# Two Sturm sweeps in place of three, with an interpolated eigenvalue and a 15-stage WY inversion

### What does this kernel compute?

```python
# first layer
deg = jnp.sum(A, axis=0) + jnp.sum(A, axis=1) - jnp.diagonal(A)
L_norm = d_inv_sqrt[:, None] * (jnp.diag(deg) - A) * d_inv_sqrt[None, :]
_, U = jnp.linalg.eigh(L_norm)
agg = jnp.einsum('mn,bnd->bmd', U.T, features)
h = jax.nn.relu(agg @ W1 + b1)
out = h @ W2 + b2
return jnp.einsum('nm,bmd->bnd', U, out)
# around it: h = relu(layernorm(x)); x = x + first(h, adj); h = relu(layernorm(x)); x = x + second(h, adj)
```

### What does the change do?

The widths become 64 and 128: the third sweep goes, and with it 8 of 24 chunks. In the second sweep the 32 points of a cell now include both its ends (the step is divided by 31), all points of a lane share one power-of-two scale, and the end polynomial `m4` is kept; the eigenvalue is placed in its last cell by the linear interpolation of `m4` between the two points around the crossing. The WY inversion must fit the 16 chunks that are left: its stages 4 to 9 now hold both the update of `RT` from the squaring before and the next squaring, and the weight transposes move from the even chunks 2 to 16 to each of the chunks 1 to 8.

```diff
-    WIDTH = (64, 128, 64)
+    WIDTH = (64, 128)
+    WY_LAST = 2 * NCH * SWEEPS - 1
+    SQUARINGS = 7
...
-                elif i == 21:
+                elif i == WY_LAST:
                     pool.wait_ge(act, 30)
                     g.tensor_tensor(QTp[:]...
...
-                elif 3 <= i <= 16:
-                    if i % 2 == 1:
-                        act.wait_ge(S["wy_pool"], 4)
-                        evac(Pm, 1); evac(PmT, 2)
-                    else:
-                        evac(RT, 3)
+                elif i == 3:
+                    act.wait_ge(S["wy_pool"], 4)
+                    evac(Pm, 1); evac(PmT, 2)
+                elif i <= 9:
+                    evac(RT, 3); evac(Pm, 1); evac(PmT, 2)
+                elif i == 10:
+                    evac(RT, 3)
...
-                    if n == 20:
+                    if n == 14:
                         act.wait_ge(S["pre_ready"], 1)
...
-                    if n % 2 == 0 and 2 <= n <= 16:
-                        m = n // 2 - 1
+                    if 1 <= n <= 8:
+                        m = n - 1
...
-                    r = (i - 3) // 2
-                    if i % 2 == 1:
-                        pe.wait_ge(act, 4 + 3 * r)
-                        mm256(1, PmT, Pm)
-                        mm256(2, Pm, PmT).then_inc(me, 1)
-                    else:
-                        pe.wait_ge(act, 6 + 3 * r)
-                        if r == 0:
-                            pe.wait_ge(pool, 4)
-                        mm256(3, Pm, RT, plus=(RT,)).then_inc(me, 1)
+                elif i <= 2 + SQUARINGS:
+                    r = i - 3
+                    pe.wait_ge(act, 4 + 3 * max(r - 1, 0) + 2 * min(r, 1))
+                    if r == 1:
+                        pe.wait_ge(pool, 4)
+                    if r:
+                        mm256(3, Pm, RT, plus=(RT,))
+                    mm256(1, PmT, Pm)
+                    mm256(2, Pm, PmT).then_inc(me, 1)
+                elif i == 10:
+                    pe.wait_ge(act, 24)
+                    mm256(3, Pm, RT, plus=(RT,)).then_inc(me, 1)
...
-                    step = step / f
+                    step = step / (f - 1)
...
+                            for i in range(2):
+                                mark(ts(by_lanes(pr[:, i, 0:w].bitcast(I32)), pm[:, i, f // 2:w:f].bitcast(I32).unsqueeze(2).to_broadcast([P, LANES, f]),
+                                        -1, 0x7F000000, ALU.mult, ALU.add))
...
-                    link(tt(junk3[:, :, 0:f], total.rearrange("p (q i) -> p q i", q=LANES), tau_col[:]..., ALU.is_lt))
-                    link(v.tensor_reduce(cnt[:], junk3[:, :, 0:f], AX.X, ALU.add))
+                    link(tt(under, by_lanes(total), tau_col[:].unsqueeze(2).to_broadcast([P, LANES, f]), ALU.is_lt))
+                    mark(tt(crossing, under[:, :, 0:f - 1], under[:, :, 1:f], ALU.subtract))
+                    mark(v.tensor_reduce(cnt[:], under, AX.X, ALU.add))
+                    tt(ends_p[:, 0, :, 0:f - 1], crossing, by_q[:, :, 0:f - 1], ALU.mult)
+                    mark(tt(ends_p[:, 1, :, 0:f - 1], crossing, by_q[:, :, 1:f], ALU.mult))
+                    mark(ts(cnt[:], cnt[:], -1.0, 0.0, ALU.add, ALU.max))
+                    link(v.tensor_reduce(size[:], ends_p[:, :, :, 0:f - 1], AX.X, ALU.add, apply_absolute_value=True))
+                    link(stt(out=frac[:], in0=size[:, 0], scalar=TINY, in1=size[:, 1], op0=ALU.add, op1=ALU.add))
+                    link(v.reciprocal(frac[:], frac[:]))
+                    link(tt(frac[:], frac[:], size[:, 0], ALU.mult))
+                    link(tt(cnt[:], cnt[:], frac[:], ALU.add))
...
-                ins = ts(lamj[rows, :], lo[rows, o:LANES:2], 0.5 * step, bnd[rows, 2:3], ALU.add, ALU.mult)
+                ins = ts(lamj[rows, :], lo[rows, o:LANES:2], bnd[rows, 2:3], None, ALU.mult)
```

More of the change, by code:

```diff
@@ L143, in gnn_kernel @@
         cnt = sb("cnt", [P, LANES]); lo = sb("lo", [P, LANES]); junk3 = RC[:].rearrange("p n j -> p (n j)")[:, 2 * PTS:2 * PTS + 64 * LANES].rearrange("p (q w) -> p q w", w=64); lamj = sb("lamj", [P, 2])
+        size = sb("size", [P, 2, LANES]); frac = sb("frac", [P, LANES])
+        rc_flat = RC[:].rearrange("p n j -> p (n j)")
         dl4, q4, r4, gam, delta, aa, bb, zl, zr = (o_rows[:, i:j] for i, j in (
@@ L372, in _ @@
             g.tensor_tensor(gate_b[:], gate_in[:, 0], gate_in[:, 1], ALU.add).then_inc(S["biases"], 1)
-            for i in range(1, 22):
+            for i in range(1, WY_LAST + 1):
                 wy(i)
-                if i in (2 * NCH, 4 * NCH):
+                if i % (2 * NCH) == 0:
                     s = i // (2 * NCH)
@@ L508, in wy @@
             def wy(i):
-                if 1 <= i <= 21:
-                    act.wait_ge(S["wy_pe"], i)
+                act.wait_ge(S["wy_pe"], i)
                 if i == 1:
@@ L514, in wy @@
                     evac(PmT, 1)
-                elif 3 <= i <= 16:
-                    if i % 2 == 1:
-                        act.wait_ge(S["wy_pool"], 4)
-                        evac(Pm, 1); evac(PmT, 2)
-                    else:
-                        evac(RT, 3)
-                elif i == 17:
+                elif i == 3:
[5 more added lines that the diff above has]
+                    evac(RT, 3)
+                elif i == 11:
                     evac(Rm, 1, -1.0)
-                elif i == 18:
+                elif i == 12:
                     evac(Yn, 2)
-                elif i == 19:
+                elif i == 13:
                     evac(RT, 1)
-                elif i == 20:
+                elif i == 14:
                     evac(RVT, 2)
-                elif i == 21:
+                elif i == 15:
                     evac(QT, 1, -1.0)
@@ L547, in _ @@
                             a(sgn[:, :, 0], unit_row.unsqueeze(1).to_broadcast([P, 2, PTS]), ACT.Copy).then_inc(S["sgn_carry"], 1)
-                    if 1 <= n <= 21:
+                    if n >= 1:
                         wy(n)
-                    if n == 20:
+                    if n == 14:
                         act.wait_ge(S["pre_ready"], 1)
@@ L734, in wy @@
                     tr256(1, Pm).then_inc(me, 1)
-                elif i <= 16:
-                    r = (i - 3) // 2
-                    if i % 2 == 1:
-                        pe.wait_ge(act, 4 + 3 * r)
-                        mm256(1, PmT, Pm)
-                        mm256(2, Pm, PmT).then_inc(me, 1)
-                    else:
-                        pe.wait_ge(act, 6 + 3 * r)
-                        if r == 0:
-                            pe.wait_ge(pool, 4)
-                        mm256(3, Pm, RT, plus=(RT,)).then_inc(me, 1)
-                elif i == 17:
+                elif i <= 2 + SQUARINGS:
[10 more added lines that the diff above has]
+                    mm256(3, Pm, RT, plus=(RT,)).then_inc(me, 1)
+                elif i == 11:
                     pe.wait_ge(act, 25)
                     tr256(1, RT).then_inc(me, 1)
-                elif i == 18:
+                elif i == 12:
                     pe.wait_ge(act, 26)
                     mm256(2, MT, Rm, plus=(ident, ident)).then_inc(me, 1)
-                elif i == 19:
+                elif i == 13:
                     pe.wait_ge(act, 27)
                     mm256(1, Yn, RT).then_inc(me, 1)
-                elif i == 20:
+                elif i == 14:
                     pe.wait_ge(act, 28)
                     mm256(2, RT, VT).then_inc(me, 1)
-                elif i == 21:
+                elif i == 15:
                     pe.wait_ge(act, 29)
@@ L1170, in changes, with by_lanes @@
                 tt(chg[:, :, o:o + 8, 0:w], sgn[:, :, o + 1:o + 9, 0:w], sgn[:, :, o:o + 8, 0:w], ALU.mult).then_inc(S["chg_ready"], 1)
+            def by_lanes(t):
+                return t.rearrange("p (q i) -> p q i", q=LANES)
             def pair(j, w):
@@ L1240, in _ @@
                         dve.wait_ge(S["dve_link"], scale)
-                        mark(ts(pr[:, :, 0:w].bitcast(I32), pm[:, :, 0:w].bitcast(I32), -1, 0x7F000000, ALU.mult, ALU.add))
+                        if s == 0:
+                            mark(ts(pr[:, :, 0:w].bitcast(I32), pm[:, :, 0:w].bitcast(I32), -1, 0x7F000000, ALU.mult, ALU.add))
+                        else:
+                            for i in range(2):
+                                mark(ts(by_lanes(pr[:, i, 0:w].bitcast(I32)), pm[:, i, f // 2:w:f].bitcast(I32).unsqueeze(2).to_broadcast([P, LANES, f]),
+                                        -1, 0x7F000000, ALU.mult, ALU.add))
                         scale = n_link[0]
@@ L1288, in _ @@
                 else:
-                    link(tt(junk3[:, :, 0:f], total.rearrange("p (q i) -> p q i", q=LANES), tau_col[:].unsqueeze(2).to_broadcast([P, LANES, f]), ALU.is_lt))
-                    link(v.tensor_reduce(cnt[:], junk3[:, :, 0:f], AX.X, ALU.add))
-                link(ts(cnt[:], cnt[:], -1.0, 0.0, ALU.add, ALU.max))
+                    by_q = by_lanes(m4)
```

(19 more changed lines are left out.)

### What did one profiled run look like?

One profiled execution on the slowest core, in us unless ns is written; L12 is line 12 of the kernel. 1 busy time (PEld: TensorE's weight loads), 2 busy tenths in 40 slices (PEclk: granted clock), 3 DMA queues, 4 the chain that ended last, 5 costly groups with the idle time before them and its releaser, 6 DMA issues.

```text
span 1552.5 us, 25400 instructions
## 1 busy us (share of the span) xinstructions
PE 1246.1 (80%) x5862; PEld 1006.8 (65%) x5862; DVE 1231.8 (79%) x6134; ACT 680.9 (44%) x2428; POOL 356.8 (23%) x1884
## 2 busy tenths in 40 slices
PE   5888888999986667777455665466999999999998
PEld 4666677777764555555334343264778789999997
DVE  7999999988888888888899999996772355555555
ACT  2333333344443444322132543341334587968676
POOL 5233333333345555555300000002000011010100
PEclk9999999999999999999988787787999999999999
DMA  6000000000000000000000000000000000000001
GB/s 177 1 1 1 1 1 1 1 1 1 2 1 1 1 1 1 1 1 1 1 1 0 1 1 0 1 1 1 1 1 1 1 1 1 1 1 28 1 29 55
DMA packets 23404, 12.65 MB, mean 8 GB/s; under 512 B 5075, under 2 KB 22230, under 8 KB 23254
## 3 DMA queue, kind: packets, MB, share of 16 engines
q1 hardware_dynamic: 23254, 11.03, 2.6%
HBM read 6.83 MB, written 4.19 MB: 7 GB/s over the span
## 4 chain that ended last, share of the span: by engine, by line
DVE 56%; PE 32%; issue 9%; ACT 2%; DVEq 1%; DMA 0%; POOL 0%; POOLq 0%
PE bank L888 8%; DVE A L1127 5%; PE bank L890 5%; PE bank L897 4%; DVE RC L1210 4%; DVE O L1218 4%; DVE junk L1060 3%; DVE zc L1121 3%; DVE pa L1206 3%; DVE wk L1111 3%; DVE O L1214 3%; DVE pc L1084 3%; PE pair L888 3%; DVE gqn L1098 2%; DVE A L1117 2%
## 5 line engine op out<-in xcount | busy, mean ns | idle before, releaser
L494 ACT ACTIVATE ncp<-pc,RC 128x2 f32<-128x2 f32 (+1 forms) x254 | 75.0, 295 | 305.6 <-DVE RC L1087 305.6
L715 PE MATMUL bank<-O,y 128*128 128x2 f32 x510 | 142.4, 349 | 65.2 <-DVE y L1060 59.6
L700 PE MATMUL bank<-ident,O 128*128 128x128 f32 x382 | 148.2, 457 | 51.4 <-DVE O L1104 38.2
L645 ACT ACTIVATE H<-bank,gate_b 128x128 f32<-128x128 f32 (+2 forms) x468 | 166.9, 466 | 50.9 <-PE bank L890 37.9
L715 PEld LDWEIGHTS bank<-O,y 128*128 128x128 f32 x510 | 127.8, 311 | 77.6 <-issue 72.0
L700 PEld LDWEIGHTS bank<-ident,O 128*128 128x128 f32 x382 | 60.1, 198 | 139.6 <-DVE O L1104 139.6
L723 PE MATMUL pair<-ident,pc 128*128 128x128 f32 x381 | 145.4, 451 | 4.5 <-DVE pc L1084 1.1
L888 PE MATMUL bank<-O,WlT 128*128 128x128 f32 (+1 forms) x672 | 144.9, 327 | 4.6 <-DVE O L1486 2.8
L323 POOL TENSOR_TENSOR ym<-y,below 128x2 f32<-128x2 f32 (+1 forms) x254 | 49.1, 193 | 351.2 <-DVE y L1070 250.3
L1117 DVE SCALAR_TENSOR_TENSOR A<-pair,cx,A 128x254 f32<-128x254 f32 (+63 forms) x380 | 121.6, 320 | 0.4 <-issue 0.2
L888 PEld LDWEIGHTS bank<-O,WlT 128*128 128x128 f32 x672 | 110.8, 191 | 16.4 <-ACT H L645 8.3
(11 more groups left out here) (458 smaller groups left out, 3465.9 us busy)
## 6 DMA issues: line engine op xcount, KB each, us to landing
X<-in_x SPq DMA_DIRECT2D x2, 2048.0 KB, 11.4
out<-X SPq DMA_DIRECT2D x32, 128.0 KB, 1.9
adj_sb<-in_adj SPq DMA_DIRECT2D x1, 256.0 KB, 2.9
W1s<-in_L_gnn_W SPq DMA_DIRECT2D x1, 64.0 KB, 8.9
W2s<-in_L_gnn_W SPq DMA_DIRECT2D x1, 64.0 KB, 3.1
Wg0s<-in_L_gnn_Wg SPq DMA_DIRECT2D x1, 64.0 KB, 2.8
Wg1s<-in_L_gnn_Wg SPq DMA_DIRECT2D x1, 64.0 KB, 2.8
Wl<-in_L_gnn_Wih SPq DMA_DIRECT2D x1, 0.5 KB, 6.5
```

The lines of the kernel that those rows point to most:

```text
L494: a(ncp[:, bs], pc[:, bs], ACT.Identity, scale=RC[:, k, 1:2]).then_inc(S["ncp_ready"], 1)
L645: ins = a(gates[:, q, i, 0:n], gate_at(p, q, i), fn, bias=gate_b[:, p - 1, i:i + 1])
L700: ins = nc.tensor.transpose(xb[:, b * P:(b + 1) * P], R[:, b, k, 0:1].to_broadcast([P, P]), idf)
L715: ins = mm(sb_[:, 0:2], y[:, 1:2].to_broadcast([P, P]), R[:, 1, k, :], start=True, stop=(k >= P - 1))
```

### What were the times without the change?

| what | value |
|---|---|
| median of 3 runs | 1554.34 us (1554.03 to 1554.41) |
| profiled execution | span 1552.5 us, from the first to the last instruction; the profile gives no other time of it |
| busy in the span | PE 80%, DVE 79%, ACT 44%, POOL 23% |
| chain that ended last | DVE 56%, PE 32%, issue 9%, ACT 2% |

### What was expected?

The prediction took DVE to bound the sweeps and PE the layers; -67.45 + 0.30 + 0.75 + 1.00 = -65.4 us gave a span of 1487.1 us, with 1.84 us 1488.9 us; range 1486.8 to 1493.5 us.

### What happened to the run time?

Faster: a run takes 4.2% less time than it did.

The changed kernel takes 1488.38 us (median of 4 runs, 1488.35 to 1488.90) against 1554.18 us before (median of 4, 1553.60 to 1554.41): a ratio of 0.9578, with a 95% interval of 0.9564 to 0.9591. The forecast was 1488.9 us.

What follows compares the result with a forecast made beforehand.

Steps and rivals of the forecast that it cites:

- The third sweep: From last cell search to eigenvalues on DVE: 70.15 us with the sweep become 2.70 us of interpolation, -67.45 us.
- The tail of 2.70 us: Interpolation on DVE between comparison and eigenvalues: wide operations, a reduction and small ones, summed to 2.70 us.
- The ends of the first sweep: ACT has two more copies, 0.48 us each, ahead of the copied ends that DVE uses: +0.75 us.
- PE is just in time: First sweep: PE finishes stage 7 at 836.94 us, when ACT could begin to copy at 836.93 us.
- The 7.95 us a chunk: PE's summed work in a fused chunk of the first sweep, against 7.34 us for DVE's plain chunk.
- the rival of a late PE: First sweep: PE falls behind; 1494.9 us for one whole stage at low clock, 1491.5 us for part; chance 0.16.
- QTp beside DVE: End of second sweep: POOL's QTp instruction holds up DVE's operations, +1.0 us, range 0 to 1.4 us.
- the two readings: DVE's loss beside POOL's QTp instruction: 1.0 us from the profile row, 0.4 us higher by the skill's rule.
- Scales: Second sweep, chunks 4 and 7: one DVE instruction becomes two, 0.2 to 0.6 us in all, taken as +0.3 us.
- Behind the eigenvalues: After the sweeps: POOL's and PE's side work is done in time and everything moves as a block, 0 us.
- the 3 us I had left for it: POOL's spare time, some 3 us, before DVE waits for it to clear `uv` behind the sweeps.

Runs made afterwards that it cites:

- e8: The changed kernel as it is, run again on another chip beside two edited kernels: median 1488.83 us.
- e1: Changed kernel, but at the end of the first sweep ACT copies the ends ahead of stage 7's three copies and the weights' copy: 1487.45 us.
- e6: Changed kernel, but the weight transposes and their copies move from chunks 4 to 8 to chunks 10 to 14: 1488.84 us.
- e2: Changed kernel, but POOL's addition for QTp is gone: PE adds minus the identity and ACT writes QTp with the sign turned: 1487.39 us.
- e3: Changed kernel, but POOL does the addition that makes QTp twice, one behind the other: 1489.28 us.

### Why was the prediction right, and where it was off?

- **The third sweep, -67.45 us:** measured -67.46 us. The tail of 2.70 us was 2.69 us (2.68 us in e8), since each of its instructions was read off a row of the same size, and those that wait were counted apart from those that don't.
- **The ends of the first sweep, +0.75 us:** +1.15 us, and 1.59 us in e8. The mechanism, two more copies ahead of the ends, was right (e1 takes 0.87 us back). The step that failed is "PE is just in time": it was late by 0.27 us in one profile and by 0.71 us in the other. Stage 7 took 6.15 us (830.35 to 836.50 us) instead of 6.04 us, and ACT's first copy began another 0.20 us behind it, a hand-over for which the working had nothing. The 7.95 us a chunk was right as a number (7.97 us) and wrong as a reason: I added up PE's work, and e6 shows that the loop of a stage and its three copies takes that long even with less work on PE. And part of a low clock in stage 4, 0.44 us, went to the end, which the working at the full clock left out. Of the rival of a late PE this is a small form, less than the 2 to 3 us that it gave to part of a stage; no whole stage ran at the lower level.
- **QTp beside DVE, +1.0 us:** L1264 took 1.09 us more, and without POOL's instruction 1.07 us are gone (e2). The place was also right: the first product behind L1170 of the kernel before. The rule of the Trainium skill, SBUF — State Buffer, Who interferes with whom, would have given 1.4 us; the rows agree with its mechanism, and what DVE lost lies between the two readings, nearer to that of the row.
- **Scales, +0.3 us:** the two instructions that replace one took 0.35 us together and 0.27 us from start to start, where one took 0.20 us: 0.07 us more, twice 0.14 us. The broadcast operand did not make them slower, as I had allowed for.
- **Not in the sum:** in the second sweep 0.2 us were regained, which is 1.09 + 0.14 - 1.02 us. Before, DVE had to wait a little for PE's totals: their reduction (L1272) started 0.40 us behind the instruction ahead of it, and starts 0.22 us behind it now. Whatever delays DVE earlier in that place, POOL or the scales, takes up this wait. And the sweeps started 0.59 us earlier; such starts moved by 1 us from chip to chip with the same kernel or a like one, and no run shows that the change has a part in it.
- **Behind the eigenvalues, 0:** 0.08 us. POOL stood idle for 5.4 us before it cleared `uv`, more than the 3 us I had left for it, and PE waited 29.0 us for DVE instead of 25.5 us.

The errors (+0.4 at the ends, -0.3 in the second sweep, -0.6 at the start) partly cancel; the sum was off by 0.4 us in the span and 0.5 us in the time. That it came so close is in part luck: the start is not in it, and can move by more than the whole error.

### What carries over to other kernels?

When a stretch of the bounding engine is removed, take the difference between two landmarks that both kernels have, and then walk along the other engines to the next joint: what was spread over the removed stretch is now in front of someone, here ACT's copies ahead of the ends and POOL's addition beside DVE. Order by who is waited for: a copy that the next engine needs goes ahead of copies that have a whole chunk of time. And price a repeated stage by the loop that it closes through another engine, not by one engine's work.

### What did the runs show that I had not expected?

- A DVE instruction with one tensor operand, a tensor-scalar on 128x128, was held up by POOL for its duration: 1.18 us instead of 0.24 us (e3). The Trainium skill, SBUF — State Buffer, Who interferes with whom, names tensor-scalar among the operations that can contend with GpSimd; this row agrees.
- By the rows the held-up instruction is the one that starts after POOL does. L1175 of the changed kernel, which began 0.73 us before POOL's instruction for `QTp` and was still running beside it, took the same 1.22 us as L1170 before; in e3 a product that began 0.01 us before POOL's second instruction took its usual 0.28 us, though so small a distance says little. The small arrays of 128x15 elements that POOL writes next, 0.13 to 0.37 us each, held up nothing that shows: L1267 and L1268 beside them took 0.24 and 0.28 us.
- The same kernel can have two times 0.5 us apart, and the profiles of the changed kernel put the difference where PE's low clock level falls: in a stage with time to spare, or in the next one, behind 2.56 us of idle time. Not every such pair comes from there: e6 has 1488.60 and 1488.62 us beside 1489.06 and 1489.16 us, and the profile is of 1489.06 us, with stage 4's first products at 1.13 us. What made that execution longer is not shown.
